# Expert weights in 18 pieces in order of use, gate and up in shared banks, silu between the products

## What was changed

The weights are laid out on the host in 18 pieces of 1,024 columns: twelve that hold gate and up together, four for each third of the 768 hidden columns, and six of down. Each third's gate and up (256 columns each) share one PSUM bank of 512 columns and one matmul. Silu, multiply, transposes and the copies of h are done by thirds, between the products. The silu table is loaded once, by hand. The first six pieces are loaded in the routing stage. The region of late tiles grows, and the DMA scratch is set to 8192.

```diff
-PIECE = 768
+THIRDS = 3
+FT = F // THIRDS
+PIECE = 1024
 PIECES = WCOLS // PIECE
-MP = PIECES // 3
+TPC = DC * 2 * FT // PIECE
+GUP = THIRDS * TPC
 RAW = 6
...
+SCRATCH = 8192
...
@@ route, sync engine
+            for q in range(RAW):
+                sp.dma_start(m.raw[q], weights[0, q]).then_inc(w.raw_in[q], 16)
...
@@ experts, tensor engine
+            def gate_up(i):
+                for c in range(DC):
+                    for a, b in PARTS:
+                        mm = nc.tensor.matmul(m.ps[:, i, :], m.xT[a][:, c, :], m.third[i][b][:, c, :],
+                                              start=(c == 0 and (a, b) == PARTS[0]),
+                                              stop=(c == DC - 1 and (a, b) == PARTS[-1]))
+                mm.then_inc(gu_done, 1)
+
+            def turn_h(k, i):
+                pe.wait_ge(h_ready, k * THIRDS + (i + 1))
+                for s in range(2):
+                    c = 2 * i + s
+                    mm = nc.tensor.transpose(turned_at[i][:, s * P:(s + 1) * P], m.ex[:, c * P:(c + 1) * P], m.ident[:])
+                mm.then_inc(h_turned, 1)
+
+            def down(k, i):
+                pe.wait_ge(hhi_ready, k * THIRDS + (i + 1))
+                for part, (a, b) in enumerate(PARTS):
+                    if part == 2:
+                        pe.wait_ge(hT_ready, k * THIRDS + (i + 1))
+                    for c in (2 * i, 2 * i + 1):
+                        for half in range(2):
+                            mm = nc.tensor.matmul(m.ps[:, 4 + half, :], m.hxT[a][:, c, :],
+                                                  m.down[b][:, c, half * 512:half * 512 + 512],
+                                                  start=(c == 0 and part == 0), stop=(c == FC - 1 and part == 2))
                 return mm
...
                     pe.wait_ge(xT_ready, k * 2 + 2)
-                    pe.wait_ge(lo_done, e * PIECES + MP)
-                    for i in range(2):
-                        product([m.ps[:, i, 0:FH]], m.xT, m.gate, range(DC), FH, at=i * FH).then_inc(gu_done, 1)
-                    pe.wait_ge(lo_done, e * PIECES + 2 * MP)
-                    for i in range(2):
-                        product([m.ps[:, 2 + i, 0:FH]], m.xT, m.up, range(DC), FH, at=i * FH).then_inc(gu_done, 1)
+                    pe.wait_ge(lo_done, e * PIECES + TPC)
+                    gate_up(0)
+                    pe.wait_ge(taken, k + 2)
+                    pe.wait_ge(lo_done, e * PIECES + 2 * TPC)
+                    gate_up(1)
+                    turn_h(k, 0)
+                    pe.wait_ge(lo_done, e * PIECES + 3 * TPC)
+                    gate_up(2)
+                    turn_h(k, 1)
                     pe.wait_ge(gathered, k * 16 + 32)
-                    turn_x(0, XFIRST)
+                    turn_x()
                     pe.wait_ge(hot_ready, k + 3)
-                    pe.wait_ge(silu_ready, k * 2 + 2)
                     make_list()
...
+                    down(k, 0)
+                    turn_h(k, 2)
+                    down(k, 1)
+                    down(k, 2).then_inc(down_done, 1)
...
@@ experts, scalar engine
+            nc.scalar.preload_act_table(ACT.Silu)
...
             def block_work(k, more, e):
-                act.wait_ge(gu_done, k * 4 + 2)
+                silu(k, 0)
                 if more:
-                    for q in range(AHEAD):
-                        high(e + 1, q)
...
+                    high(e + 1, 0, 1, 2, 3)
+                silu(k, 1)
+                keep_h(k, 0)
                 if more:
...
+                    high(e + 1, 4, 5, 6, 7)
+                silu(k, 2)
+                keep_h(k, 1)
+                keep_x(k + 1)
+                act.wait_ge(listed, k + 3)
                 take_list()
...
                 if more:
...
+                    high(e + 1, 8, 9)
+                keep_h(k, 2)
                 if more:
...
+                    high(e + 1, 10, 11)
                 act.wait_ge(meta_ready, k + 3)
                 act.wait_ge(landed, k + 1)
                 act.wait_ge(down_done, k + 1)
...
                 if more:
-                    for q in range(2 * MP, 3 * MP):
-                        high(e + 1, q)
-
+                    high(e + 1, *range(GUP, PIECES))
...
@@ experts, vector engine
             def block_work(k, more, e):
+                times_up(k, 0)
                 if more:
...
+                    low(e + 1, 0, 1, 2, 3)
+                times_up(k, 1)
+                low_h(k, 0)
                 if more:
...
+                    low(e + 1, 4, 5, 6, 7)
+                times_up(k, 2)
+                low_h(k, 1)
+                low_x(k + 1)
                 if more:
...
+                    low(e + 1, 8)
+                low_h(k, 2)
+                if more:
+                    low(e + 1, 9, 10, 11)
                 dve.wait_ge(listed, k + 3)
                 one_hot(k + 3)
                 if more:
...
+                    low(e + 1, *range(GUP, PIECES))
```

More of the change, by code:

```diff
@@ L40 @@
 E, TOPK, F = 64, 8, 768
-FC, FH = F // P, F // 2
+FC = F // P
 EDGES = 40000
@@ L60 @@
 WCOLS = 3 * DC * F
-PIECE = 768
+THIRDS = 3
+FT = F // THIRDS
+PIECE = 1024
 PIECES = WCOLS // PIECE
-MP = PIECES // 3
+TPC = DC * 2 * FT // PIECE
+GUP = THIRDS * TPC
 RAW = 6
-XFIRST = 5
-AHEAD = 6
+SCRATCH = 8192
 PADROWS = P
 EPS = 1e-5
+LATE = RAW * PIECE + 3 * D + F + T * P // 2 + D + 2 * F
 ROWS = {}
@@ L147, in placed @@
         return nc.alloc_sbuf_tensor_at(name, [P, n], F32R, offset=at)
[L149 to L152, removed]
     m.whi = placed("whi", arena_at, WCOLS)
     m.wlo = placed("wlo", arena_at + 4 * WCOLS, WCOLS)
-    m.gate, m.up, m.down = zip(matrices(m.whi), matrices(m.wlo))
+    q = TPC * PIECE
+    m.third = [[v[:, i * q:(i + 1) * q].rearrange("p (c f) -> p c f", c=DC) for v in (m.whi, m.wlo)]
+               for i in range(THIRDS)]
+    m.down = [v[:, GUP * PIECE:].rearrange("p (c d) -> p c d", c=FC) for v in (m.whi, m.wlo)]
     late_at = (nc.sbuf_base + 31) // 32 * 32
-    late = sb("late", [P, 11648])
+    late = sb("late", [P, LATE])
     lat = [ROWLEN]
@@ L189, in memory @@
     m.h = sb("h", [P, T, DB])
[L190 to L196, removed]
+    m.raw = [late[:, i * PIECE:(i + 1) * PIECE] for i in range(RAW)]
+    at = RAW * PIECE
+    m.xg = late[:, at:at + D]
+    m.ex = late[:, at + D:at + D + F]
+    m.yo = late[:, at + D + F:at + 2 * D + F]
+    at += 2 * D + F
+    m.oh = late[:, at:at + T * P // 2].bitcast(BF16).rearrange("p (t s) -> p t s", t=T)
+    at += T * P // 2
+    m.xT = [placed(f"xT{i}", late_at + 4 * (at + i * D), D)[:, :].rearrange("p (c n) -> p c n", c=DC)
             for i in range(2)]
-    m.hxT = [placed(f"hxT{i}", late_at + 4 * (part + 2 * D + i * F), F)[:, :].rearrange("p (c n) -> p c n", c=FC)
+    m.hxT = [placed(f"hxT{i}", late_at + 4 * (at + 2 * D + i * F), F)[:, :].rearrange("p (c n) -> p c n", c=FC)
              for i in range(2)]
@@ L250, in build @@
         w = Names()
+        w.raw_in = [ctx.enter_context(nc.semaphore(f"raw_in{i}")) for i in range(RAW)]
         w.w1_in, w.w2_in, w.rows_in, w.cols_in, w.gatew_in, w.made = (
@@ L258, in build @@
         combine(nc, m, w, x, wd1, wd2, wout, xn2, out)
-        route(nc, m, tabd)
-        experts(nc, m, weights, xn2, out)
+        route(nc, m, w, tabd, weights)
+        experts(nc, m, w, weights, xn2, out)
 def row(m, name, i=0, n=None):
@@ L1169, in _, with route @@
                 dve.drain()
-def route(nc, m, tabd):
+def route(nc, m, w, tabd, weights):
     with ExitStack() as ctx:
@@ L1304, in _, with experts @@
             sp.wait_ge(tab_in, 16)
-def experts(nc, m, weights, xn2, out):
+def experts(nc, m, w, weights, xn2, out):
     with ExitStack() as ctx:
@@ L1317, in sem @@
             return ctx.enter_context(nc.semaphore(name))
-        raw_in = [sem(f"raw_in{i}") for i in range(RAW)]
         hi_done, lo_done = sem("hi_done"), sem("lo_done")
@@ L1326, in experts, with pair @@
         block = ctx.enter_context(nc.Block())
+        turned_at = [m.ps[:, bank, 0:2 * P] for bank in (3, 0, 3)]
         def piece(v, q):
             return v[:, q * PIECE:(q + 1) * PIECE]
+        def pair(v):
+            return v.rearrange("p (c n) -> p c n", c=2)
         @block.sync
         def _(sp):
[L1333 to L1336, removed]
+            for q in range(RAW, PIECES):
+                sp.wait_ge(lo_done, q - RAW + 1)
+                sp.dma_start(m.raw[q % RAW], weights[0, q]).then_inc(w.raw_in[q % RAW], 16)
             with sp.Fori(1, E) as e:
@@ L1340, in _ @@
                     sp.dma_start(m.raw[q % RAW], weights[bass.ds(e, 1), q].rearrange("o p n -> (o p) n")
-                                 ).then_inc(raw_in[q % RAW], 16)
+                                 ).then_inc(w.raw_in[q % RAW], 16)
         @block.tensor
@@ L1346, in make_list, with turn_x @@
                 for t in range(T):
-                    mm = nc.tensor.matmul(m.ps[:, 1, 2 * P:2 * P + 6], m.oh[0:TP, t, :], m.sw[0:TP, t, :],
```

(118 more changed lines are left out.)

6 lines of the change are left out of this document (removed).

## The program it belongs to

```python
def _L0_ffn_ref(hidden_states, gate_w, w_gate, w_up, w_down):
    x = hidden_states.reshape(-1, D)                      # 1250 x 1024
    scores = softmax(x @ gate_w.T)                        # 64 experts
    topk_w, topk_ids = top_k(scores, 8)
    topk_w = topk_w / (topk_w.sum(-1) + 1e-20)
    sorted_tokens = x[sort_idx // 8]
    g = ragged_dot(sorted_tokens, swap(w_gate), group_sizes)   # 1024 -> 768
    u = ragged_dot(sorted_tokens, swap(w_up), group_sizes)     # 1024 -> 768
    h = silu(g) * u
    out = ragged_dot(h, swap(w_down), group_sizes)             # 768 -> 1024
    ...                                                        # weighted sum per token
x = x + gnn(xn) + mix(xn)
x = x + _L0_ffn_ref(layernorm(x), ...)
```

## Baseline

| | |
|---|---|
| median of 3 runs | 4667.02 us (4660.06 to 4700.41) |
| span of the profiled execution | 4695.4 us |
| PE busy | 4232.7 us (90%) |
| VectorE busy | 2583.5 us (55%) |
| ScalarE busy | 2056.4 us (44%) |
| conversion of a piece, low part (VectorE, x1536) | 953 ns |
| conversion of a piece, high part (ScalarE, x1536) | 846 ns |
| table loads charged to conversions (x63) | 80.8 us |
| hardware DMA queue | 648.17 MB, 40.2% of 16 engines' span |

### Profiler output for the unedited kernel

How to read it: one execution, slowest core, us unless ns; L and a number is a source line. 1 busy time by engine, 2 the same in 40 slices (tenths; PEclk the granted TensorE clock), 3 DMA queues, 4 the chain that set the end, 5 groups by cost and what they waited for, 6 DMA issues and landing times.

```text
span 4695.4 us, 76741 instructions
## 1 busy us (share of the span) xinstructions
PE 4232.7 (90%) x24933; PEld 3689.2 (79%) x24934; DVE 2583.5 (55%) x4186; ACT 2056.4 (44%) x3196; POOL 773.6 (16%) x1114
## 2 busy tenths in 40 slices
PE   3899988889894899999999999999999999999999
PEld 3699838855442788988888899888989888888888
DVE  3232238832566565565565554766564556666664
ACT  3222100001100565565565554666555556666663
POOL 0000000000000222222222222222222222222222
PEclk7999959999897999999999999999999999999999
DMA  2011000000221686686686665878675667778774
GB/s 70 25 37 37 12 32 0 0 14 0 98 66 55 197 267 206 197 272 215 195 264 198 209 216 169 275 229 263 209 246 168 226 197 235 261 255 271 254 261 135
DMA packets 271796, 767.37 MB, mean 163 GB/s; under 512 B 29801, under 2 KB 33249, under 8 KB 271593
## 3 DMA queue, kind: packets, MB, share of 16 engines
q1 hardware_dynamic: 239190, 648.17, 40.2%
q0 software_dynamic: 32544, 118.38, 10.8%
HBM read 699.05 MB, written 67.39 MB: 163 GB/s over the span
## 4 chain that ended last, share of the span: by engine, by line
issue 35%; DMA 19%; POOLq 8%; POOL 6%
DMA out<-late,idx 19%; POOLq L1574 4%; POOL late L1579 2%; POOL meta L1571 2%; POOL meta L1573 1%; POOLq L1578 1%; POOLq L1599 1%; POOLq L1570 1%; POOLq L1568 1%; POOL meta L1567 0%; POOLq L1592 0%; POOLq L1597 0%; POOLq L1602 0%; POOLq L1595 0%; POOLq L1603 0%
## 5 line engine op out<-in xcount | busy, mean ns | idle before, releaser
L1485 DVE TENSOR_TENSOR wlo<-late,whi 128x768 fp32r<-128x768 f32 x1536 | 1386.7, 953 | 730.9 <-ACT whi L1413 726.2
L1363 PE MATMUL ps<-whi,xT 128*128 128x384 f32 x6848 | 1760.0, 335 | 2.1 <-DVE xT L1502 2.1
L1413 ACT ACTIVATE whi<-late 128x768 fp32r<-128x768 f32 x1536 | 1223.0, 846 | 219.4 <-DMA late<-in_weights 192.0
L1363 PEld LDWEIGHTS ps<-whi,xT 128*128 128x128 f32 x6848 | 1239.8, 188 | 6.9 <-issue 2.8
L1363 PE MATMUL ps<-wlo,xT 128*128 128x384 f32 x3424 | 1146.2, 335 | 0.0
L1363 PE MATMUL ps<-whi,hxT 128*128 128x512 f32 x2568 | 845.1, 404 | 29.6 <-ACT hxT L1437 28.3
L1363 PEld LDWEIGHTS ps<-wlo,xT 128*128 128x128 f32 x3424 | 643.7, 188 | 4.0
L1363 PEld LDWEIGHTS ps<-whi,hxT 128*128 128x128 f32 x2568 | 496.5, 193 | 162.2 <-ACT hxT L1437 59.6
L1363 PE MATMUL ps<-wlo,hxT 128*128 128x512 f32 x1284 | 519.3, 404 | 0.0
L1515 DVE TENSOR_TENSOR late<-ps,late 128x384 f32<-128x384 f32 x214 | 113.3, 554 | 404.3 <-PE ps L1363 285.2
L1453 ACT ACTIVATE late<-ps,meta 128x512 f32<-128x512 f32 x214 | 135.3, 683 | 397.0 <-PE ps L1363 396.8
(11 more groups left out here) (242 smaller groups left out, 4652.2 us busy)
## 6 DMA issues: line engine op xcount, KB each, us to landing
late<-in_weights SPq DMA_DIRECT2D x1536, 384.0 KB, 4.7
arena<-in_wqkv SPq DMA_DIRECT2D x48, 256.0 KB, 2.6
arena<-in_x POOLq DMA_DIRECT2D x10, 500.0 KB, 9.1
out<-arena SPq DMA_DIRECT2D x10, 500.0 KB
xn<-arena SPq DMA_DIRECT2D x10, 500.0 KB
arena<-in_wout SPq DMA_DIRECT2D x1, 4096.0 KB, 22.2
late<-in_rows SPq DMA_DIRECT2D x1, 3125.0 KB
arena<-in_x SPq DMA_DIRECT2D x6, 500.0 KB
```

The lines of the kernel that those rows point to most:

```text
L1363: mm = nc.tensor.matmul(o, left[i][:, c, :], right[j][:, c, at + half * width:at + (half + 1) * width], start=(first and c == chunks[0] an ...
L1413: nc.scalar.activation(piece(m.whi, q), m.raw[q % RAW], ACT.Copy).then_inc(hi_done, 1)
L1485: nc.vector.tensor_tensor(piece(m.wlo, q), m.raw[q % RAW], piece(m.whi, q).bitcast(F32), ALU.subtract).then_inc(lo_done, 1)
```

## Forecast, written ahead of the run

TensorE, not at its peak, was taken to bound the expert stage. From 4667 us, 284 us of gain, 70 us of added waits and 10 us of early loading gave 4443, shaded to 4450 us, range 4380 to 4540.

## Timing with the edit

Run time went down by 4.4%.

| | before | after |
|---|---|---|
| median | 4678.12 us (4660.06 to 4700.41, 4 runs) | 4470.95 us (4468.32 to 4492.43, 4 runs) |
| ratio, 95% interval | | 0.9561 (0.9518 to 0.9605) |
| profiled span | 4695.4 us | 4471.2 us |

The page of the changed kernel: span, busy time of the engines, TensorE's clock in 40 slices, and the groups of the conversions (busy us, mean ns of one, idle time before them).

The account below looks back on a forecast made before the run.

Parts of the forecast that it names:

- the cause of the wait at the list: Expert stage: the list's matmuls waited for silu behind six conversions and a table load, 112.5 us in 26 of 88 blocks.
- The table load: ScalarE, expert stage: a 1.28 us load ahead of silu, which the change drops; no separate gain given.
- The undisturbed block: Expert stage: a block without waits falls from 27 to 26.7 us, against 29.35 us a period; at most 284 us gained.
- Merging gate and up: TensorE, expert stage: gate and up become 72 matmuls of 512 columns, 16.3 us instead of 16.6.
- The waits that stay: Expert stage: 70 us allowed for waits, with single-block experts short of weight supply and silu queued between conversions.
- The early load: Routing stage: weight pieces loaded during routing bring about 10 us.
- The way to the other side: Silu's second and third parts wait behind late weights, 6 us in each of 63 last blocks: about 4750 us; slower 0.03.

## Looking back

### Why the prediction came out right, and which of its reasons did not

The forecast was 4450 us in a range of 4380 to 4540, faster; measured were 4470.95 us.

**The main cause.** The expert stage (from the first output copy to the last) became 186.1 us shorter. Of that, 118 us lie in the 28 of its 106 block periods that belong to experts with a single block, in which all weights of the next expert have to come and be converted: they fell from 34.5 to 30.3 us, the others only from 27.5 to 26.6 us. Two parts of the change are enough for the 118 us, more weight bytes in flight and ScalarE's table loads taken away; a new place for silu isn't needed. The kernel before with only two more weight buffers of the old size, and the smaller DMA scratch that makes room for them, ran the stage 96.4 us shorter; with only the table loaded once, 49.7 us; with the larger pieces, their larger buffers and the table together, 132.2 us. Its single-block periods were then 30.2 us, the same as those of the changed kernel (30.3 us), though its silu still stood behind the conversions. The remaining 54 us (186.1 - 132.2) lie in the other blocks: 26.6 us a period with thirds and wide products, 27.3 us without. Two things are not shown: what the changed kernel would take with the old buffers, and what the smaller scratch does by itself, since every run with more buffers has it.

Transfers nearly fill the single-block periods: the DMA engines were busy for 0.93 of them before and 0.96 after. They weren't the only bound before, for the lone table took 1.35 us off each with the same bytes to move.

How bytes in flight help is shown only in part. Six buffers of 384 KB hold 2.4 MB, six of 512 KB 3.1 MB. One single-block period of the kernel before moved 298 GB/s and the same one 338 after, so a head start of 0.8 MB would be worth some 2.4 to 2.7 us by an estimate from these two rates. But it would be worth that once for a row of such experts, because while one follows another as many bytes have to come as go. The 11 single-block periods that stand directly behind another fell from 34.2 to 31.1 us with eight buffers, nearly as much as the other 17 (34.7 to 31.0 us), so a head start is not the cause, or not alone. What the traces do show is that TensorE stood still for less time and kept more of its clock: in the mean of these periods before it was idle for 5.01 us and busy for 29.48 us at a granted clock of 0.90, with eight buffers idle for 2.38 us and busy for 28.67 us at 0.95, while the other blocks before kept it busy for 27.04 us at 1.00. By an estimate some 2.4 us (29.48 - 27.04) of a single-block period before were thus the price of the lower clock behind the waits, and 0.8 us of it came back with eight buffers.

The Trainium skill's page "DMA: Bandwidth & Descriptors" (section "Where 436 GB/s comes from") puts what one core gets between HBM and SBUF at about 358 GB/s. As a ceiling the trace of this one core doesn't bear it out: two microseconds of that block before moved 407 GB/s (the last two columns are the DMA share and GB/s).

```profile
3006.00:3008.00 2.00, 2.00 (x13) 2.00 (x13) 1.06 (x2) 1.72 (x3) 0.00 (x0) 1.00 1.01 407
```

**Step that failed: the cause of the wait at the list.** The prediction read the 112.5 us that TensorE's list waited for silu as silu's place behind six conversions and a table load, looked for the gain in the new order of the engines, and had no term for the larger buffers, of which two alone are worth 96.4 us. Silu's place is what the wait's end shows, but not what could be taken away: with silu and multiply moved ahead in the kernel before, the program took 4819.9 us, 3% more, because VectorE stood idle for the up product, 699.3 us against 248.3, while pieces lay unconverted and held the buffers. Silu moved ahead on ScalarE alone wasn't tried. In the block that moved 298 GB/s it could have brought h at most 1.32 us earlier, because VectorE's multiply waited for silu only that long behind its own six conversions:

```profile
3014.01 1.02 DVE L1515 TENSOR_TENSOR late<-ps,late 128x384 f32<-128x384 f32 x2 [1.32 <-ACT late L1431]
```

The six conversions ahead of silu were late themselves: they began after 1.87 us of waiting for their weights. In the changed kernel silu ahead of the conversions is needed for another reason: with the first silu and multiply put back behind four conversions, the stage became 152.6 us longer, since the new order asks for h earlier.

**The table load** was named and given no share. The kernel before loads a table 168 times in this stage, 168 x 1.283 = 216 us of ScalarE; loading it once is worth 49.7 us alone.

**The undisturbed block**, one in which TensorE hardly waits, was put at 26.7 us and took 26.44 us, so (29.35 - 26.44) x 106 = 308 us were to be had, not 284. Merging gate and up gave little, as forecast (16.49 to 16.36 us); the stretch between up and down shrank from 2.55 to 1.58 us.

**The waits that stay** were put at 70 us and measured 122 us, the changed kernel's expert stage of 2925.0 us less 106 x 26.44: the mis-sized term. Single-block experts hold 28 x 3.82 = 107 us of it. That transfers make a good part of these waits, as the prediction said, is shown: with half of each weight transfer left out, which took 26% off the time of the weight packets, the periods fell from 30.3 to 27.8 us.

**The early load** was given 10 us. Kernels with it came from routing to the first output copy some 3 us sooner than those without; the kernel before and the changed one differ by 6.8 us there.

**Luck.** With the measured terms the sum is 4667 - 308 + 122 - 3 = 4478 us, near the 4470.95. The forecast of 4450 came close because 24 us too little gain and 52 us too few waits partly cancel, and because the larger buffers, which it left out, can account for most of what it looked for in silu's new place.

**The way to the other side**, 6 us of stall in all 63 last blocks, did not come: it needed late weights in every expert's last block. Experts with two or more blocks have a first block in which only the six pieces of down are converted while the buffers fill, and the periods of their last blocks stay at 26.45 us in the mean.

### What to carry to other kernels

Where a wait ends behind a queue of work, look at what that work itself waited for: moving the waiter ahead can stop the supply. Where a stretch of the program keeps the DMA engines nearly full, try more bytes in flight before rearranging engines; in the kernel before, two more buffers alone were worth half of what this change gained in its stage. When the order of two engines is changed, check that neither now stands still for the other, count the clock that a wait costs beside the wait, and check the total per class of block, not the mean over all.

### What the runs showed of the hardware that was not expected

The granted clock of one early stretch differed from execution to execution where the code does not. In the window of 600 to 700 us it was 0.56 or 0.57 in the profiles of the kernel before and of four of the experiments, so mostly at 1.2 GHz, with the first output copy at 1570.2 to 1575.5 us; it was 0.86 in those of the changed kernel and of the other three, with the first output copy at 1537.1 to 1539.0 us. Some 32 us, 0.7% of the whole, thus come and go without any change to the expert stage. The kernel is not what decides it: of the 14 executions of the kernel before beside the experiments, seven had a mean granted clock of 0.953 to 0.955 and took 4656.36 to 4667.96 us, and seven had 0.945 to 0.947 and took 4692.32 to 4702.70 us. The gap between the groups fits the 32 us; that the early stretch makes it in each of them was not traced.

A table load cost ScalarE no more than its own time. In the kernel before, the conversions end at 3006.07 + 5.63 = 3011.70 us, the load takes from 3011.72 us, and silu starts 1.29 us later:

```profile
3006.07 5.63 ACT L1413 ACTIVATE whi<-late 128x768 fp32r<-128x768 f32 x6 [1.87 <-DMA late<-in_weights]
...
3013.01 0.87 ACT L1431 ACTIVATE late<-ps 128x384 f32<-128x384 f32 x2
```

The Trainium skill's page "ScalarE: Activation LUTs" (section "What ACT_TABLE_LOAD costs") gives 1283 ns for the load, as here, and about 1380 ns more for a drain at every switch; this trace doesn't show the second part. Of the 105 loads ahead of silu, 70 start within 0.1 us of the end of the instruction before, and behind 98 the next starts within 0.1 us. With one load by hand no further one appears in the expert stage, though silu and copies alternate in it.
